# Normalisation chain of a decoder's second stage: moved to other steps, with the reciprocal root made on VectorE

**Profile.** One profiled execution on the slowest core, in us unless ns is written; L12 is line 12 of the kernel. 1 busy time (PEld: TensorE's weight loads), 2 busy tenths in 40 slices (PEclk: granted clock), 3 DMA queues, 4 the chain that ended last, 5 costly groups with the idle time before them and its releaser, 6 DMA issues. The chain is left out here.

```text
span 3493.6 us, 52659 instructions
## 1 busy us (share of the span) xinstructions
PE 3107.0 (89%) x19340; PEld 2532.3 (72%) x19340; DVE 1690.5 (48%) x3672; ACT 1403.8 (40%) x2345; POOL 726.0 (21%) x564
## 2 busy tenths in 40 slices
PE   5888898958989988999999957999999999999997
PEld 4667777746777767777777735888788878888886
DVE  5888888843555555555555532333233322323232
ACT  5777777624555555555555521111111111111111
POOL 0000000001111121111111113242424242423343
PEclk9899999978999999999999977999999999999999
DMA  2111111122111111111111002131313131313132
GB/s 92 32 37 46 42 42 42 45 68 100 36 41 35 35 45 54 35 35 35 35 41 35 16 27 102 49 97 55 87 53 91 49 91 49 101 53 89 55 85 58
DMA packets 96194, 193.83 MB, mean 55 GB/s; under 512 B 18656, under 2 KB 28640, under 8 KB 94016
## 3 DMA queue, kind: packets, MB, share of 16 engines
q1 hardware_dynamic: 80912, 160.78, 14.9%
q0 software_dynamic: 15152, 31.26, 4.2%
HBM read 144.19 MB, written 47.82 MB: 55 GB/s over the span
## 5 line engine op out<-in xcount | busy, mean ns | idle before, releaser
L1612 DVE CAST f_hh<-f_hf 128x448 fp32r<-128x448 f32 x256 | 116.9, 457 | 891.7 <-ACT f_hf L1636 859.1
L1636 ACT ACTIVATE f_hf<-f_h 128x448 f32<-128x448 f32 x256 | 139.6, 545 | 1015.8 <-PE f_h L1672 987.6
L1688 PE MATMUL f_y<-f_w2h,f_hh 128*128 128x512 f32 x896 | 357.9, 399 | 0.0
L1559 POOL TENSOR_TENSOR f_w1l<-f_raw,f_w1h 128x512 fp32r<-128x512 f32 x130 | 183.4, 1411 | 828.5 <-DVE f_w1h L1594 828.3
L1688 PE MATMUL f_y<-f_w2h,f_hl 128*128 128x512 f32 x896 | 354.1, 395 | 0.0
L1688 PE MATMUL f_y<-f_w2l,f_hh 128*128 128x512 f32 x896 | 352.3, 393 | 0.0
L1247 ACT COPY c_pT<-c_psum 125x672 f32<-125x672 f32 x256 | 184.2, 719 | 311.7 <-PE c_psum L1353 309.9
L1255 ACT ACTIVATE c_s_sb<-c_s_sb,c_nmx 112x750 f32<-112x750 f32 x256 | 236.0, 922 | 161.9 <-DVE c_nmx L1091 159.0
L1672 PE MATMUL f_h<-f_xTh,f_w1h 128*128 128x448 f32 x1024 | 262.2, 378 | 32.5 <-ACT f_hf L1636 16.8
L1353 PEld LDWEIGHTS c_psum<-c_ident,c_s_sb 112*125 112x125 f32 x1536 | 204.1, 198 | 84.4 <-issue 78.1
L1672 PE MATMUL f_h<-f_xTl,f_w1h 128*128 128x448 f32 x1024 | 256.0, 372 | 0.0
(11 more groups left out here) (243 smaller groups left out, 5970.0 us busy)
## 6 DMA issues: line engine op xcount, KB each, us to landing
f_raw<-in_w SPq DMA_DIRECT2D x132, 512.0 KB
c_craw<-in_ctxT SPq DMA_DIRECT2D x16, 1125.0 KB, 5.5
a_x_in<-in_x SPq DMA_DIRECT2D x9, 896.0 KB, 5.6
a_xr<-in_x SPq DMA_DIRECT2D x8, 896.0 KB, 5.9
x_dram<-a_xr SPq DMA_DIRECT2D x8, 896.0 KB, 4.8
q_dram<-a_q SPq DMA_DIRECT2D x32, 224.0 KB, 5.3
c_q<-q_dram SPq DMA_DIRECT2D x16, 448.0 KB, 5.2
c_x<-x_dram SPq DMA_DIRECT2D x16, 448.0 KB, 5.6
```

The source lines that it names most:

```text
L1559: pool.tensor_tensor(w1s[1][:, n % NSLOT].rearrange("p k c -> p (k c)"), raw1[:, g % 2, n % 2, :], w1s[0][:, n % NSLOT].rearrange("p k c - ...
L1612: dve.tensor_copy(hs[0][:, l % 2, c * HC:c * HC + HC], hf[:, c, :]).then_inc(h_hi, 1)
L1636: act.activation(hf[:, c, :], H[:, 0:HC], ACT.Gelu_apprx_tanh).then_inc(free, 1)
L1688: mm = pe.matmul(Y[t][:], hs[a][:, l % 2, 128 * t:128 * t + 128], w2s[b][:, l % NSLOT, :], start=j == 0 and q == 0, stop=j == FB - 1 and q ...
```

**Old kernel.**

| Quantity | Value |
|---|---|
| Time, median of 3 | 3497.4 us |
| Profiled execution: its time, its span | 3495.34 us, 3493.6 us |
| Granted clock of TensorE, mean | 0.943 of full |
| Busy: TensorE, VectorE, ScalarE, GpSimd | 3107.0, 1690.5, 1403.8, 726.0 us |
| Second stage, from one L1261 to the next | 78.7 us (13 of them, 907.7 to 1851.5 us) |
| Between 850 and 1950 us: TensorE busy | 86% to 93% in windows of 100 us |
| L1261, L1255 table loads of ScalarE, each | 1283 ns, once an iteration each |
| L1120, L1122 (two small operations of VectorE) | 170, 161 ns |
| L1116, L1118 (the two before them) | 688, 2275 ns |

**Task.**

```python
x = x + self_attention(layernorm(x))            # first stage
q, k, v = layernorm(x) @ W_q, context @ W_k, context @ W_v      # 8 heads of 64
attn = softmax(where(mask, q @ k.T / 8, -max))
x = x + (attn @ v) @ W_o + b_o                  # second stage
xf = layernorm(x)                               # (x - m) / sqrt(v + 1e-5)
scores = softmax(xf @ w_router)                 # top 2 of 8, a slot for each in its expert
x = x + sum of weight * (gelu(xf @ w1) @ w2) + bias             # third stage
```

**Modification.** The plan of units changes: K(0,0) goes to step 6, K(0,1) and XT(0) to step 7, XT(1) to step 8, RT to step 10. On VectorE the second residual goes from step 4 to 5, the statistics of each half follow its own residual, the LayerNorm goes from step 5 to 6 and the first part of the routing from 10 to 11. ScalarE's reciprocal root is replaced by 13 operations of VectorE: a first guess from the exponent bits and three Newton steps of three operations. ScalarE casts the next context at the beginning of step 4 instead of its end. GpSimd's addition of the bias goes from step 8 to 9 and waits for the normalised rows; the store of these comes first. ScalarE's evacuations of XT go the way of the projections'. (A semaphore is also renamed, in lines left out here.)

```diff
@@ -772,7 +772,7 @@
         xo = sb("xo", [R, 2, C])
         xn = sb("xn", [R, 2, C])
         xnT = sb("xnT", [128, 2, KC * R])
-        stats, mv, rstd, nt = sb("stats", [R, 2, 6]), sb("mv", [R, 2, 2]), sb("rstd", [R, 2]), sb("nt", [R, 2, 2])
+        stats, mv, rstd, nt = sb("stats", [R, 2, 6]), sb("mv", [R, 2, 2]), sb("rstd", [R, 2]), sb("nt", [R, 3, 2])
         eps = sb("eps", [R, 1])
 
         L2 = [R, 2, E]
@@ -793,6 +793,7 @@
         zero = sb("zero", [128, C])
 
         ROUTE = 21
+        NEWTON = 13
 
         psum = ctx.enter_context(nc.psum_tensor("c_psum", [128, 8, 512], F32))
         scb = [psum[:, 0:2], psum[:, 2:4]]
@@ -816,8 +817,8 @@
         RT, PRE = ("RT", 0, 0), ("PRE", 0, 0)
 
         PLAN = {0: ([], [K(3, 1)], []), 1: ([], [PV(3)], [V(1, 0)]), 2: ([], [V(1, 1)], []), 3: ([], [V(1, 2), OUT(0)], []),
-                4: ([], [OUT(1)], []), 5: ([], [PV(0)], []), 6: ([], [XT(0)], []), 7: ([K(0, 0)], [K(0, 1)], [XT(1)]),
-                8: ([], [K(1, 0)], []), 9: ([], [PV(1)], [RT]), 10: ([], [V(0, 0)], []), 11: ([K(1, 1)], [K(2, 0)], []),
+                4: ([], [OUT(1)], []), 5: ([], [PV(0)], []), 6: ([], [K(0, 0)], []), 7: ([], [K(0, 1)], [XT(0)]),
+                8: ([], [K(1, 0)], [XT(1)]), 9: ([], [PV(1)], []), 10: ([], [V(0, 0)], [RT]), 11: ([K(1, 1)], [K(2, 0)], []),
                 12: ([], [V(0, 1)], []), 13: ([], [PV(2)], [PRE]), 14: ([], [V(0, 2)], []), 15: ([K(2, 1)], [K(3, 0)], [])}
         LATE = (K(3, 1), V(1, 0), V(1, 1), V(1, 2))
         START = [K(0, 0), K(0, 1), K(1, 0), K(1, 1), K(2, 0), V(0, 0), V(0, 1), V(0, 2), K(2, 1), K(3, 0)]
@@ -834,7 +835,7 @@
         SPLIT = {k: [u for u in us if u[0] == "K"] for k, us in ORDER.items()}
 
         def projections(kind, s, slots):
-            return [u for u in units(kind, s, slots) if u[0] in ("K", "V")]
+            return [u for u in units(kind, s, slots) if u[0] in ("K", "V", "XT")]
 
         def number(lists, i, kind, unit):
 
@@ -866,6 +867,8 @@
 
         def unit_places(kind, unit):
             what, m, a = unit
+            if what == "XT":
+                return xnT[:, m, :], bank(kind, unit)[:, 0:KC * R]
             if what == "K":
                 return kT[:, m, K0[a]:K0[a] + KW[a]], bank(kind, unit)[:, 0:KW[a]]
             return v[:, 2 * a:2 * a + 2, 256 * m:256 * m + 256], bank(kind, unit)[0:JB].rearrange("p (b c) -> p b c", b=2)
@@ -894,7 +897,8 @@
         rec_made, p_made = sem("rec_made"), sem("p_made")
         o_hi = sem("o_hi")
         x1b_made, xo_made = sem("x1b_made"), sem("xo_made")
-        stats_made, mv_made, root_made, rstd_made, xn_made = (sem(n) for n in ("stats_made", "mv_made", "root_made", "rstd_made", "xn_made"))
+        stats_made = [sem("stats_made0"), sem("stats_made1")]
+        mv_made, root_made, rstd_made, xn_made = (sem(n) for n in ("mv_made", "root_made", "rstd_made", "xn_made"))
         newton = sem("newton")
         lg_made, le_made, route, sel_made, slots_made, sent = (sem(n) for n in ("lg_made", "le_made", "route", "sel_made", "slots_made", "sent"))
 
@@ -964,10 +968,10 @@
 
             def store(i):
 
+                wait_apart(sp, xn_made, i * 2)
+                sp.dma_start(flat(one(xn_v, i - 1), "r j c"), xn[:]).then_inc(xn_stored, 16)
                 wait_apart(sp, xo_made, i)
                 sp.dma_start(flat(one(out_v, i - 1), "r j c"), xo[:]).then_inc(out_stored, 16)
-                wait_apart(sp, xn_made, i * 2)
-                sp.dma_start(flat(one(xn_v, i - 1), "r j c"), xn[:]).then_inc(xn_stored, 16)
 
             def body(i, kind, more):
                 if more:
@@ -1026,9 +1030,9 @@
 
             def tail(i, kind, s):
 
-                if s == 8:
+                if s == 9:
+                    wait_apart(pool, xn_made, i * 2)
                     pool.wait_ge(out_stored, i * 16 - 16)
-                    pool.wait_ge(gen_free[BANK[kind, OUT(1)]], uses_before(i, kind, OUT(1)) + 1)
                     pool.tensor_tensor(xo[:], x1[:], bi[:, None, :].broadcast_to([R, 2, C]), ALU.add).then_inc(xo_made, 1)
                 if s == 14 and kind != "end":
                     add_bias(i)
@@ -1100,26 +1104,33 @@
                 b = BANK[kind, OUT(j)]
                 dve.wait_ge(gen_full, number(ORDER, i, kind, OUT(j)) + 1)
                 dve.tensor_tensor(x1[:, j, :], x1[:, j, :], gen[b][0:R, :], ALU.add).then_inc(gen_free[b], 1)
-                if j == 0:
-                    return
-                for j in range(2):
-                    wait_apart(dve, gen_free[BANK[kind, OUT(j)]], uses_before(i, kind, OUT(j)) + 1)
-                    ins = dve.bn_stats(stats[:, j, :], x1[:, j, :])
-                ins.then_inc(stats_made, 1)
-                wait_apart(dve, stats_made, i)
-                for j in range(2):
-                    dve.bn_aggr(mv[:, j, :], stats[:, j, :]).then_inc(mv_made, 1)
+                wait_apart(dve, gen_free[b], uses_before(i, kind, OUT(j)) + 1)
+                dve.bn_stats(stats[:, j, :], x1[:, j, :]).then_inc(stats_made[j], 1)
+                wait_apart(dve, stats_made[j], i)
+                dve.bn_aggr(mv[:, j, :], stats[:, j, :]).then_inc(mv_made, 1)
 
             def layernorm(i):
 
-                dve.wait_ge(root_made, i)
-                dve.tensor_tensor(nt[:, 0, :], rstd[:], rstd[:], ALU.mult).then_inc(newton, 1)
-                dve.wait_ge(newton, i * 3 - 2)
-                dve.scalar_tensor_tensor(nt[:, 1, :], mv[:, :, 1], LN_EPS, nt[:, 0, :], ALU.add, ALU.mult).then_inc(newton, 1)
-                dve.wait_ge(newton, i * 3 - 1)
-                dve.tensor_scalar(nt[:, 0, :], nt[:, 1, :], -0.5, 1.5, ALU.mult, ALU.add).then_inc(newton, 1)
-                dve.wait_ge(newton, i * 3)
-                dve.tensor_tensor(rstd[:], rstd[:], nt[:, 0, :], ALU.mult).then_inc(rstd_made, 1)
+                half_var, square, product = nt[:, 0, :], nt[:, 1, :], nt[:, 2, :]
+                done = [0]
+
+                def then(ins):
+
+                    done[0] += 1
+                    ins.then_inc(newton, 1)
+                    dve.wait_ge(newton, i * NEWTON - NEWTON + done[0])
+
+                dve.wait_ge(mv_made, i * 2)
+                then(dve.tensor_scalar(half_var, mv[:, :, 1], LN_EPS, -0.5, ALU.add, ALU.mult))
+                then(dve.tensor_scalar(square, mv[:, :, 1], LN_EPS, None, ALU.add))
+                then(dve.tensor_scalar(rstd[:].bitcast(I32), square.bitcast(I32), 1, None, ALU.logical_shift_right))
+                then(dve.tensor_scalar(rstd[:].bitcast(I32), rstd[:].bitcast(I32), -1.0, float(0x5f3759df), ALU.mult, ALU.add))
+                for step in range(3):
+                    then(dve.tensor_tensor(square, rstd[:], rstd[:], ALU.mult))
+                    then(dve.tensor_tensor(product, square, half_var, ALU.mult))
+                    then(dve.scalar_tensor_tensor(rstd[:], product, 1.5, rstd[:], ALU.add, ALU.mult))
+                assert done[0] == NEWTON
+                dve.sem_inc(rstd_made, 1)
                 dve.wait_ge(xn_stored, i * 16 - 16)
                 dve.wait_ge(rstd_made, i)
                 for j in range(2):
@@ -1184,11 +1195,11 @@
                     dve.tensor_copy(slotu[:], slotf[:]).then_inc(slots_made, 1)
 
             def tail(i, kind, s):
-                if s in (3, 4):
-                    residual(i, kind, s - 3)
-                elif s == 5:
+                if s in (3, 5):
+                    residual(i, kind, s // 4)
+                elif s == 6:
                     layernorm(i)
-                elif s == 10:
+                elif s == 11:
                     routing(i, kind, 0)
                 elif s == 14:
                     routing(i, kind, 1)
@@ -1256,14 +1267,9 @@
                                accum_out=den[:, h:h + 1]).then_inc(e_made, 1)
 
             def tail(i, kind, s):
-                if s == 4:
-                    act.wait_ge(mv_made, i * 2)
-                    act.activation(rstd[:], mv[:, :, 1], ACT.Abs_reciprocal_sqrt, bias=eps[:]).then_inc(root_made, 1)
-                elif s in (7, 8):
-                    unit = XT(s - 7)
-                    act.wait_ge(gen_full, number(ORDER, i, kind, unit) + 1)
-                    act.copy(xnT[:, s - 7, :], bank(kind, unit)[:, 0:KC * R]).then_inc(gen_free[BANK[kind, unit]], 1)
-                elif s == 10:
+                if kind == "end" and s in (7, 8):
+                    evacuate(i, kind, XT(s - 7))
+                elif s == 11:
                     act.wait_ge(gen_free[BANK[kind, RT]], uses_before(i, kind, RT) + 1)
                     act.activation(lg[:], lg[:], ACT.Exp).then_inc(le_made, 1)
 
@@ -1280,6 +1286,10 @@
                     if s:
                         for unit in projections(kind, s - 1, (1, 2)):
                             evacuate(i, kind, unit)
+                    if s == 4 and kind != "last":
+
+                        act.wait_ge(gen_full, number(ORDER, i, kind, V(1, 2)) + 1)
+                        hi_of_context(i + 1)
```

(15 more changed lines are left out.)

**Predicted.** Second stage bound by TensorE and its own order of work: waits fall from 7 us to about 3.5, clock returns 1 to 1.5; about 5 us in each of 15 iterations, 75 us, giving 3422 us, range 3375 to 3468.

**After the run.** New time over old: 0.9699, so faster.

After the change the kernel takes 3390.7 us (median of 4 runs, 3388.5 to 3393.1); the kernel before, 3495.2 us (4 runs). The ratio is 0.9699, 95% interval 0.9687 to 0.9711: 104 us less. The forecast was 3422 us, in a range from 3375 to 3468.

What follows compares the result with a forecast made beforehand.

Steps and rivals of the forecast that it cites:

- the three waits: TensorE, second stage, each iteration: 2.5 us for c_mx before the scores, 2.0 for c_xn, 2.5 for c_xnT's copy; 7 us in all.
- a new wait of 3 us: TensorE at the next scores: mask about 2 us late if GpSimd's addition holds VectorE's scaling, on top of about 1 us.
- The clock's term: Granted clock, second stage: 3.6 us lost an iteration; it still falls in most, but for shorter, returning 1 to 1.5 us.
- The wait left for c_xn: TensorE at c_xn: 13 operations take 2.7 us, about 3 us of projection runs meanwhile, so 0.6 us of wait is left.
- The table loads: ScalarE: two loads of 1.28 us each go away; with the moved statistics, the longer wait for c_mx should go.

**Why the prediction was right, and where it was not.**

- **Main cause of the measured outcome.** TensorE had waited three times in each iteration around the normalisation: 2.0 us for the mask before the scores, 2.3 us for the normalised rows c_xn and 2.5 us for ScalarE's copy of the transposed c_xn. Other places for the same work remove most of this: in the timelines the second residual and its statistics stand behind the mask instead of before it, and two projections stand between the scores and the first transpose. With these places alone (root on ScalarE, cast and addition as before) the kernel took 3387.3 us where the kernel before took 3513.1 us in the same set of runs, a ratio of 0.9641; the full change gave 0.9699. In the full change TensorE's idle time fell from 7.6 to 2.7 us an iteration, and 2.0 us more came from the clock. What each of the moved parts is worth by itself was not measured.
- **The forecast said faster, 3422 us; 3390.7 us came.** The direction and the three waits were right, though the wait for c_xn is 2.3 us an iteration and not 2.0: eight waits had been spread over nine iterations. The gain was 104 us instead of 75.
- **The step that failed: a new wait of 3 us.** The prediction let GpSimd's addition, which now starts when c_xn is made, hold VectorE's next scaling, so that the scores come 3 us late. In the changed kernel the scaling starts 0.06 us before the addition and takes 0.61 us; the scores wait 0.91 us, the part that the forecast had put at about 1 us. So 2.1 us an iteration of the cost that was forecast did not come. Together with 0.5 to 1.0 us more from the clock, less the 0.6 us that the wait for c_xn was longer (both below), this is about the 2 us in each of 15 iterations, 29 us, that were missing.
- **Why the scaling was first.** GpSimd's addition starts 0.17 us after the end of c_xn. In the changed kernel the exponential that the scaling needs was long done, so VectorE went on at once. With the root on ScalarE again, c_xn is earlier and VectorE waits 0.38 us for the exponential: the addition is first by 0.41 us, the scaling takes 2.36 us and the scores wait 2.52 us. So the mechanism is real, and its condition was missed. With the addition also back at its old trigger, that kernel went from a ratio of 0.9676 to 0.9592. The Trainium skill, "SBUF — State Buffer", section "Who interferes with whom", says that the order of issue decides which of the two is held; these runs agree: a scaling that starts 0.06 us ahead of an addition takes 0.61 us, one that starts 0.05 us behind another such addition takes 2.71 us.
- **The clock's term was a little small.** It was to fall in most iterations and return 1 to 1.5 us. It fell in 7 stretches of 12 iterations and the loss went from 3.0 to 1.0 us an iteration, so 2.0 us came back.
- **The wait left for c_xn was mis-sized.** 0.6 us was forecast, 1.23 us measured. The 13 operations take 2.5 us, then 0.31 us pass, and the two row operations take 1.00 us, 3.85 us in all, and TensorE has work for 2.8 us of it. With 4 operations behind ScalarE's root the wait was 0.5 us or nothing.
- **The table loads had no part in it that a run shows.** The prediction named their removal beside the moved statistics as what ends the wait for the mask. In the run with the new places alone both loads of 1.28 us are still there, and that wait went from 2.0 to 0.9 us, as in the full change. ScalarE has the time for them: it is busy for 461 of 860 us before the change. The Trainium skill, "ScalarE: Activation LUTs", section "What ACT_TABLE_LOAD costs", gives about 1283 ns for a load and about 2.66 us for a whole switch with its drain. Each load in this trace took 1283 ns, but ScalarE's next operation started 0.01 us behind it, so the measured switch is 1.28 us. The 13 operations alone, in the old places, made the kernel slower: 3541.8 us against 3509.8.
- **The forecast gave the early cast no term.** Alone, in the old places, it gave a ratio of 0.9849, three quarters of it by the clock. On top of the new places it adds 0.3 to 0.5%: the full change without it had a ratio of 0.9727, with it 0.9699, and the intervals touch; with the root on ScalarE and the addition at its old trigger, 3368.8 us with it (the two stores also change places) against 3387.3 us without it, in the same set of runs. Its gain and that of the new places do not add: most of what it gave alone was clock, and with the new places alone only 3.2 us of clock are lost in 860 us.

**What to carry to other kernels.**

When one engine waits several times around a short chain, first move independent work of that engine into the chain's time and put what isn't yet needed behind what is; here it mattered less who computes the chain. Before giving a GpSimd operation a new trigger, ask which VectorE operation comes next and whether its inputs are ready by then: if they are, VectorE may start first and lose nothing; if it waits some tenths of a microsecond for another engine, it can lose 2 us. Time parts of a change alone as well as on top of the rest, since the early cast was worth 1.5% in the old order and 0.3 to 0.5% on top of the new one.

**What the runs showed of the hardware.**

- A VectorE operation on 112 x 2 elements takes 0.16 us alone and 2.27 us when GpSimd's addition began 0.09 us before it; both kinds occur, those with two tensors as input (L1118 before the change) and those with one (the second of the 13 operations in the old places, 2.27 us). Not every operation of VectorE is held. The mask, which reads PSUM, took 0.93 us beside GpSimd's subtraction as well as alone; the statistics (BATCH_NORM_STATS2), begun 0.02 us after GpSimd's addition, took 0.69 us, as alone; the reciprocal of 112 x 1, begun 0.21 us after it, 0.16 us, as alone.
- The clock did not follow the length of TensorE's waits alone. In the changed kernel with the root on ScalarE again, each of the 12 waits of 2.5 us between 905 and 1765 us went with a fall (in the slowest of its four runs, the one profiled), and so did 5 of the 7 waits of 1.8 to 1.9 us for ScalarE's copy of the transposed probabilities. With the cast alone moved, in the kernel before, all 12 iterations had waits of 1.5 and 3.5 us (and ten of them a third of 1.5 us), yet the clock fell in the first five and in none of the next seven. What decides is open.
- The changed kernel with the root on ScalarE again took 3386 to 3420 us in four runs, and its mean granted clock went from 0.955 in the fastest to 0.947 in the slowest. The kernel with the new places alone stayed within 1.1 us, the changed kernel as it is within 4.6 us, the fastest kernel (root on ScalarE, early cast, the addition at its old trigger) within 7.6 us, though its profile lost only 1.2 us of clock. So a kernel in which the clock falls often can scatter by 1%, but how often it falls does not rank the scatter of the others.
- The kernel before took 3495 us in one set of runs and 3510 and 3513 us in two others. In the traces of all kernels, the stretch before the second stage ends at 767 to 769 us and the third stage lasts 1385 to 1389 us. So the difference would lie in the second stage; what it is there was not traced and stays open.
